# Cross-attention and feed-forward phase: how the attention probabilities are turned and split, where the roundings run, and the order of the work

### What is the reference?

```python
# x: rows of 512; 16 heads of 64; 77 context rows, so 16 * 77 = 1232 probabilities for each row
attn = softmax(qh @ kh.T * scale)                 # cross-attention
x = _layernorm(x + (attn @ vh) @ Wo + bo)         # "c"
h = layernorm(x, ln1_g, ln1_b)                    # "d", 512 wide
h = bitlinear(h, w1, b1)                          # rounds h to whole numbers in -128..127, 512 -> 2048
h = gelu(h)
h = layernorm(h, ln2_g, ln2_b)                    # "e", 2048 wide
h = bitlinear(h, w2, b2)                          # rounds again, 2048 -> 512
x = _layernorm(x + h)                             # "f"
```

### What does the change do?

- The probabilities stay in float32 in SBUF, and TensorE turns them: ten 128 x 128 squares by a product with the identity, in three groups (4, 4 and 2 squares) into PSUM banks 3 and 4. A ScalarE copy gathers the eight rests of 26 columns into a tile `rest` first. ScalarE writes the high halves from PSUM to `PT`, VectorE the low halves, one instruction each for a group. The DMA that turned `PT` is gone.
- The output bias enters the folded values: the first row of a tile `first` is one over the 77 columns of head 0, and a product of it with `bo` is added to block 0. The GpSimd addition `residual` is gone, and `xa` has four buffers.
- The two roundings (`d_round`, `hidden_round`) move from VectorE to ScalarE.
- One bank (`sum_bank`) serves both the output product and the second product of the feed-forward.
- The order of the stages on every engine is new, some stages lie one or two turns earlier or later, and the loop has one turn less. Of the list of VectorE, the last in the diff, only the new order is shown; the old one stands in the kernel before.

```diff
-FIRST_TURN, LAST_TURN = -2, 10
+FIRST_TURN, LAST_TURN = -2, 9
...
-            def turn_p(x):
-                if not on(x):
-                    return
-                if x == EACH:
-                    values_in(0)
-                sp.wait_ge(S["p_lo"], x * 2 + 2)
-                after(sp, "wo_full", x)
-                sp.dma_start(PT[:, :, :], pp[:, :, :].rearrange("p s n -> p (s n)"), transpose=True).then_inc(S["PT_in"], 16)
...
-            def residual(x):
-                if not on(x):
-                    return
-                pool.wait_ge(S[f"xa_in{x % 2}"], 16 * (x // 2 + 1))
-                after(pool, "c_sum", x - 2)
-                pool.tensor_tensor(x1b[:, x % 3, :], xa[:, x % 2, :], bo[:, :], ALU.add).then_inc(S["x1b_set"], 1)
...
-                divided(m - 2)
-                power_f(m - 9)
-                power_e(m - 5)
                 power_c(m - 3)
-                residual(m)
-                hidden_gain(m - 5)
+                hidden_bias(m - 5)
                 power_d(m - 3)
-                hidden_bias(m - 5)
+                power_f(m - 7)
                 biased(m - 3)
+                power_e(m - 4)
+                divided(m - 1)
+                hidden_gain(m - 4)
...
+                    if i == 0:
+                        pe.wait_ge(S["const_set"], 4)
+                        pe.wait_ge(S["bo_in"], 16)
+                        pe.matmul(dst[:, :], first[:, :], bo[:, :], start=True, stop=False)
                     if i < PAIRS:
-                        mm = pe.matmul(dst[:, :], VB[:, b, i, 0:P], wo[:, i, :], start=True, stop=True)
+                        mm = pe.matmul(dst[:, :], VB[:, b, i, 0:P], wo[:, i, :], start=(i > 0), stop=True)
...
+            def turn_p(x, gr):
+                if not on(x):
+                    return
+                dst = bank[3 + gr % 2]
+                if gr == 0:
+                    if x == 0:
+                        pe.wait_ge(S["const_set"], 4)
+                        pe.wait_ge(S["fold_lo"], 2 * KFOLDS + 2 * ROWS)
+                    pe.wait_ge(S["p_done"], x + 1)
+                if gr == 2:
+                    pe.wait_ge(S["p_rest"], x + 1)
+                after(pe, "p_lo", x * 3 + (0, -1, 1)[gr])
+                for n, i in enumerate(squares_of(gr)):
+                    tr = pe.transpose(dst[:, n * P:(n + 1) * P], pairs_of(x, i), ident[:, :])
+                tr.then_inc(S["p_T"], 1)
...
+                first_product(m - 4, 3)
+                scores(m, 1)
+                second_product(m - 6)
+                scores(m, 2)
                 output_product(m - 2)
-                scores(m, 0)
-                second_product(m - 6)
-                scores(m, 1)
-                first_product(m - 3, 0)
-                scores(m, 2)
-                first_product(m - 3, 1)
-                first_product(m - 3, 2)
-                first_product(m - 3, 3)
-                if m == 0:
-                    fold_values(1)
-                elif m == 1:
+                if m == 1:
                     for k in range(KD):
                         fold_keys(1, k)
                     fold_values(0)
+                turn_p(m - 1, 0)
+                if m == 0:
+                    fold_values(1)
+                scores(m + 1, 0)
+                first_product(m - 3, 0)
+                turn_p(m - 1, 1)
+                first_product(m - 3, 1)
+                turn_p(m - 1, 2)
+                first_product(m - 3, 2)
...
+            def p_rest(x):
+                if not on(x):
+                    return
+                if x == 0:
+                    act.wait_ge(S["const_set"], 4)
                 act.wait_ge(S["p_done"], x + 1)
-                if x == 0:
-                    act.wait_ge(S["const_set"], 2)
-                after(act, "PT_in", 16 * x)
-                for dst, src in zip(parts_of(0), pairs_of(pr[:, x % 2, :])):
-                    act.activation(dst, src, ACT.Copy, scale=PSCALE).then_inc(S["p_hi"], 1)
+                after(act, "p_T", x * 3)
+                act.activation(rest[:, :].rearrange("p (j m) -> p j m", j=PAIRS)[:, :, 0:PW - P],
+                               probs(x).rearrange("p (j m) -> p j m", j=PAIRS)[:, :, P:PW], ACT.Copy).then_inc(S["p_rest"], 1)
+            def p_high(x, gr):
+                if not on(x):
+                    return
+                n = len(squares_of(gr))
+                act.wait_ge(S["p_T"], x * 3 + gr + 1)
+                if gr == 0:
+                    after(act, "wo_full", x)
+                    if x == EACH:
+                        for i in range(2):
+                            at = slice(i * ROWS // 2, (i + 1) * ROWS // 2)
+                            act.dma_start(vw[:, :, at, :], vw_d[:, :, at, :]).then_inc(S[f"vw_in{i}"], 16)
+                act.activation(PT[:, gr * 4:gr * 4 + n, :].rearrange("p k t -> p (k t)"), bank[3 + gr % 2][:, 0:n * P],
+                               ACT.Copy, scale=PSCALE).then_inc(S["p_hi"], 1)
...
+            def d_round(x):
+                if not on(x):
+                    return
+                act.wait_ge(S["d_scale"], x + 1)
+                act.activation(hx[:, :], hx[:, :], ACT.Copy, scale=qs[:, 0:1], bias=MAGIC).then_inc(S["d_round"], 1)
...
+            def hidden_round(x):
+                if not on(x):
+                    return
+                hid = h1[:, x % 2, :]
+                act.wait_ge(S["h_scale"], x + 1)
+                act.activation(hid, hid, ACT.Copy, scale=qs[:, 1:2], bias=MAGIC).then_inc(S["h_round"], 1)
...
                 exponentials(m - 1)
-                f_normed(m - 9)
+                gelu(m - 4)
                 d_normed(m - 3)
-                gelu(m - 4)
                 squares(m - 4)
-                p_high(m - 1)
+                hidden_norm(m - 4)
+                d_round(m - 3)
                 d_whole(m - 3)
-                hidden_norm(m - 4)
-                c_normed(m - 2)
-                hidden_whole(m - 5)
-                x_high(m + 1)
-                if m == 0:
-                    fold_values_high(1)
-                elif m == 1:
+                hidden_round(m - 5)
+                p_rest(m - 1)
+                if m == 1:
                     for k in range(KD):
                         fold_keys_high(1, k)
                     fold_values_high(0)
+                p_high(m - 1, 0)
+                hidden_whole(m - 5)
+                p_high(m - 1, 1)
+                c_normed(m - 2)
+                if m == 0:
+                    fold_values_high(1)
+                x_high(m + 2)
+                f_normed(m - 7)
+                p_high(m - 1, 2)
...
-            def p_low(x):
-                if not on(x):
-                    return
-                for i, (dst, src, hi) in enumerate(zip(parts_of(1), pairs_of(pr[:, x % 2, :]), parts_of(0))):
-                    dve.wait_ge(S["p_hi"], x * 2 + i + 1)
-                    dve.scalar_tensor_tensor(out=dst, in0=src, scalar=PSCALE, in1=hi, op0=ALU.mult, op1=ALU.subtract).then_inc(S["p_lo"], 1)
+            def p_low(x, gr):
+                if not on(x):
+                    return
+                n = len(squares_of(gr))
+                dve.wait_ge(S["p_hi"], x * 3 + gr + 1)
+                dve.scalar_tensor_tensor(out=PT[:, ROWS + gr * 4:ROWS + gr * 4 + n, :].rearrange("p k t -> p (k t)"), in0=bank[3 + gr % 2][:, 0:n * P],
+                                         scalar=PSCALE, in1=PT[:, gr * 4:gr * 4 + n, :].rearrange("p k t -> p (k t)"),
+                                         op0=ALU.mult, op1=ALU.subtract).then_inc(S["p_lo"], 1)
...
                 hidden(m - 4, 1)
+                p_low(m - 2, 1)
+                hidden(m - 4, 2)
+                d_stats(m - 3)
+                hidden(m - 4, 3)
                 d_mean(m - 3)
+                p_low(m - 2, 2)
                 d_var(m - 3)
+                hidden_max(m - 5)
                 d_shift(m - 3)
                 exp_sums(m - 1)
+                e_mean(m - 4)
+                hidden_scale(m - 5)
+                f_added(m - 6)
                 d_gain(m - 3)
+                f_shift(m - 7)
+                x_low(m + 1)
+                d_bias(m - 3)
+                e_var(m - 4)
                 exp_inverse(m - 1)
                 d_max(m - 3)
+                e_shift(m - 4)
                 d_clip(m - 3)
                 if m == 0:
                     fold_values_low(1)
+                maxima(m, 1)
+                d_inverse(m - 3)
+                f_stats(m - 6)
+                d_scale(m - 3)
+                minus_maxima(m, 0)
+                maxima(m, 2)
+                c_added(m - 2)
+                c_stats(m - 2)
+                f_mean(m - 6)
+                c_mean(m - 2)
+                if m == 1:
                     for k in range(KD):
                         fold_keys_low(1, k)
                     fold_values_low(0)
+                p_low(m - 1, 0)
+                c_var(m - 2)
+                minus_maxima(m, 1)
+                f_var(m - 6)
```

(74 more changed lines are left out.)

60 lines of the change are left out of this document (3 added, 57 removed).

### What does the profiler show before the change?

How to read it: one execution, slowest core, us unless ns; L and a number is a source line. 1 busy time by engine, 2 the same in 40 slices (tenths; PEclk the granted TensorE clock), 3 DMA queues, 4 the chain that set the end, 5 groups by cost and what they waited for, 6 DMA issues and landing times. The chain is left out here.

```text
span 2685.6 us, 41930 instructions
## 1 busy us (share of the span) xinstructions
PE 2423.0 (90%) x14397; PEld 1361.1 (51%) x14450; DVE 2327.9 (87%) x4011; ACT 1759.8 (66%) x2740; POOL 1112.2 (41%) x1239
## 2 busy tenths in 40 slices
PE   7999999999999999999999999788787887878774
PEld 4555566566566566566566567444333333333331
DVE  7999788788789899888888886469999999999995
ACT  7886687587587587587577576246565656556563
POOL 1222333233233233233233333126666666666665
PEclk9999999999999999999999999899888888889887
DMA  6652442433334343332332242263334453333332
GB/s 195 184 188 93 153 146 96 147 137 111 106 127 143 126 158 135 126 134 91 120 122 74 100 157 77 79 190 72 77 66 82 76 118 79 69 81 71 75 65 61
DMA packets 294676, 302.42 MB, mean 113 GB/s; under 512 B 210624, under 2 KB 236352, under 8 KB 285504
## 3 DMA queue, kind: packets, MB, share of 16 engines
q1 hardware_dynamic: 294464, 299.74, 37.8%
HBM read 212.66 MB, written 36.70 MB: 93 GB/s over the span
## 5 line engine op out<-in xcount | busy, mean ns | idle before, releaser
L982 DVE SCALAR_TENSOR_TENSOR m_xbc<-m_raw,m_cw,m_xbc 128x512 f32<-128x512 f32 x960 | 810.7, 845 | 145.7 <-ACT m_xbc L753 122.9
L212 PE MATMUL m_pj<-m_xs,wide 128*128 128x512 f16 x1536 | 583.9, 380 | 0.8 <-ACT m_xbc L753 0.8
L213 PE MATMUL m_pj<-m_xs,wide 128*128 128x512 f16 x1536 | 583.3, 380 | 0.0
L214 PE MATMUL m_pj<-m_xs,wide 128*128 128x512 f16 x1536 | 583.1, 380 | 0.0
L410 POOL COPY m_tails<-m_raw 128x3 f32<-128x3 f32 x320 | 90.8, 284 | 748.1 <-ACT m_xbc L753 747.6
L1713 PE MATMUL a_bank<-wide,a_hqT 128*128 128x512 bf16 x487 | 165.2, 477 | 170.2 <-DVE a_h L2071 153.4
L752 ACT ACTIVATE m_raw<-m_pj 128x512 f32<-128x512 f32 x320 | 188.9, 590 | 193.7 <-PE m_pj L214 193.2
L758 ACT ACTIVATE m_xbc<-m_xbc 128x512 f32<-128x512 f32 x320 | 200.9, 628 | 74.7 <-DVE m_xbc L982 73.6
L753 ACT ACTIVATE m_xbc<-m_pj,m_cb,m_cw 128x512 f32<-128x512 f32 x320 | 246.7, 771 | 0.0
L214 PEld LDWEIGHTS m_pj<-m_xs,wide 128*128 128x128 f16 x1536 | 150.6, 98 | 182.0 <-issue 1.4
L212 PEld LDWEIGHTS m_pj<-m_xs,wide 128*128 128x128 f16 x1536 | 153.6, 100 | 161.2 <-issue 8.7
(11 more groups left out here) (232 smaller groups left out, 5713.4 us busy)
## 6 DMA issues: line engine op xcount, KB each, us to landing
wide<-parts SPq DMA_DIRECT2D x56, 1536.0 KB, 8.2
m_cumB<-cums SPq DMA_DIRECT2D x64, 512.0 KB, 3.8
m_ecB<-ecums SPq DMA_DIRECT2D x128, 128.0 KB, 3.0
parts<-wide SPq DMA_DIRECT2D x8, 1536.0 KB, 7.8
m_xin<-in_x SPq DMA_DIRECT2D x8, 1024.0 KB, 11.2
m_xr<-in_x SPq DMA_DIRECT2D x8, 1024.0 KB, 7.0
late<-in_w1T SPq DMA_DIRECT2D x16, 512.0 KB, 5.5
x<-m_xr SPq DMA_DIRECT2D x32, 256.0 KB, 2.0
```

The source lines that it names most:

```text
L212: eng.matmul(out, ahi(k), bhi(k), start=(k == 0), stop=False)
L213: eng.matmul(out, ahi(k), blo(k), start=False, stop=False)
L214: mm = eng.matmul(out, alo(k), bhi(k), start=False, stop=(k == n - 1))
L982: dve.scalar_tensor_tensor(out=acc, in0=raw[t % 2][:, k:k + T], scalar=cw[:, ch:ch + 1, k], in1=acc, op0=ALU.mult, op1=ALU.add).then_inc(S ...
```

### What were the times without the change?

| what | value |
|---|---|
| median of 3 runs | 2684.43 us |
| the profiled execution: its own time / its span | 2687.36 us / 2685.6 us |
| granted TensorE clock, mean over the span | 0.95 |
| busy over the span: TensorE (PE), VectorE (DVE), ScalarE (ACT), GpSimd (POOL) | 90%, 87%, 66%, 41% |
| busy from 2200 to 2400 us, in the second phase: PE, DVE, ACT, POOL | 158.33, 195.60, 119.29, 131.98 of 200 us |
| granted TensorE clock from 2200 to 2400 us | 0.87 |
| L1856, ScalarE over 128x2048 (mean of one) | 1908 ns |
| L1807, ScalarE, probabilities' high half, 128x1024 and 128x208 (mean of one) | 1041 and 365 ns |
| L1604, GpSimd, x plus output bias (mean of one) | 2112 ns |

### What did the forecast say?

The prediction took VectorE to set the pace of the second phase's turns before, with TensorE nearly equal after. Saving 3.5 us over 32 turns gave 2684 - 112 = 2572 us, between 2532 and 2628 us 8 times in 10.

### Did it help?

The kernel now needs 5.5% less time.

The kernel after takes 2538.45 us (median of 4 runs, 2536.97 to 2539.64), the one before 2685.77 us beside it. The ratio is 0.9451 (95% interval 0.9435 to 0.9467): 147 us faster. The profiled execution took 2536.97 us, its span is 2535.2 us.

The account below looks back on a forecast made before the run.

Parts of the forecast that it names:

- That VectorE set the pace and the change takes its load away: Second phase, steady turns: VectorE busy 26.96 of 27.6 us; roundings and SBUF low halves leave it, PSUM low halves come.
- That the large rounding was mostly a wait: VectorE's rounding of the hidden layer: 4.87 us a turn, mostly a wait, since it takes 1.29 us in the drain.
- VectorE is left with 20.8 us: VectorE's load in a turn: 27.0 - 4.9 - 0.5 - 2.7 + 1.9 = 20.8 us.
- TensorE rises to 23.5 us: TensorE's load in a turn: ten float32 turns a chunk add about 2.1 us to 21.46, at clock 0.88.
- one or two us from the clock: TensorE in a turn: with fewer gaps the clock may rise and take back one or two us.
- A turn of 24.1 us: Steady turn of the second phase after the change: 24.1 us, 3.5 us less than before.
- The wait on top of them: Steady turn: VectorE and TensorE nearly equal; five engine changes inside one fixed order should leave some wait.
- The bank that two products share: Rival: shared bank and in-order chain make every turn wait, 28.6 us, total 2716 us; slower by over 0.2%: chance 0.06.
- ScalarE and GpSimd: Loads in a turn: ScalarE from 16.5 to about 20 us with roundings, gather and PSUM reads; GpSimd loses 2.1 us.
- A saving over 32 turns, with two small products more in the start: Whole kernel: 3.5 us saved over 32 turns, 112 us; start gains two small products, end changes little.

### Why was the prediction right, and where its sizes were off?

**The outcome and its cause.** The change makes the kernel 147 us faster (2685.77 to 2538.45 us). The main cause is VectorE: it set the turn, and much of its time in a turn was waiting, inside its instructions, for GpSimd's. The rounding of the hidden layer took 4.87 us beside GpSimd's multiplication and takes 1.29 us where GpSimd is idle, 3.6 us of waiting; gain and bias of 512 columns took 2.30 and 1.59 us and now take 0.68 and 0.69, 2.5 us more. The turn fell by 6.3 us. In the kernel before, with the two roundings moved to ScalarE and nothing else, the time was 2596.03 us, 89.6 us less. With two more swaps in the lists of GpSimd and VectorE, which keep gain and bias apart from GpSimd's work, it was 2553.67 us, 42 us more of gain. All the rest of the change (turning on TensorE, low halves from PSUM, the bias in the values' product, the rest of the order) is worth the last 15 us, net, taken in this order: the traces show the turn 1.17 us shorter (22.55 to 21.38), 30 us over 26 turns, the end 6 us shorter, and the start 19 us longer. The pieces do not add in any order: in the kernel after, the roundings back on VectorE cost 29 us at a quiet place and 92 us at a busy one. VectorE's busy time in a turn fell from 26.96 to 18.61 us, 8.35: about 6.1 of it is this waiting, 1.8 the roundings' own work (1.29 and 0.48), and 0.9 the low halves (2.66 to 1.76 us). Of these, 208 columns had taken longer (1.45 us) than 1024 (1.22), a wait again: the shortest of them in the same trace took 0.37 us. So about 7.2 us of the turn before was waiting. (The lengths add up to 8.8 and not 8.35; neighbours in the timelines overlap by up to 0.1 us, and the rest of the difference was not traced.)

**That VectorE set the pace and the change takes its load away: right.** VectorE was busy for 26.96 of a turn of 27.6 us. In the new kernel with only the roundings put back, at the place where GpSimd is busy, the time was 2630.75 us, 92 us more.

**That the large rounding was mostly a wait: right**, and its 1.29 us in the last 46 us of the kernel before, where GpSimd no longer runs beside it, was the sign of it. Moving it from a busy to a quiet place in the new kernel, nothing else, took the time from 2630.75 to 2567.84 us.

**"VectorE is left with 20.8 us": too high; it was 18.61.** This is the term that was furthest off. The prediction treated the rounding as a wait and left gain and bias at the lengths of before, 2.3 us against 1.6 for two like instructions over the same 512 columns. That difference alone was a sign that they waited too. Without the 2.5 us of waiting the sum would have been 18.3 us.

**"TensorE rises to 23.5 us": too high; it was 21.04.** It added 2.1 us to a busy time read at a granted clock of 0.88. In the new turn the clock is 1.00, that is, all of it at the upper of its two levels (1.2 and 2.4 GHz). The old kernel with the roundings on ScalarE and gain and bias apart shows what the clock gave back: without the ten turns TensorE is busy there for 19.41 us of a turn at 1.00, in place of 21.46 at 0.88. And ten turns cost 1.1 us, not 2.1: four follow each other in 0.44 us (the busy time rises by 1.6, since it counts the ends that overlap with what follows). The prediction named one or two us from the clock as a possible return and did not put it into the sum.

**"A turn of 24.1 us": 21.38.** The loads of both engines from which it was worked out were too high. The wait on top of them, in the passage from engine to engine, was right in kind and size: 0.6 us were forecast. With the ten turns issued twice TensorE was busy for all of the 21.8 us of the turn, and the time was only 16 us longer; 21.8 less the 1.1 us that were added is 20.7, so TensorE needs some 0.6 us less than the 21.3 us of after's steady turn. What sets that turn is a chain between ScalarE and VectorE: from 2200 to 2300 us TensorE has 1.5 us of the chain that ended last. The bank that two products share, which the prediction named as the strongest way to a slower kernel, costs TensorE about 0.2 us a turn (3.9 us in 17 waits from 2000 to 2400 us).

**ScalarE and GpSimd.** ScalarE was forecast at about 20 us a turn and is busy for 19.18. GpSimd was to lose the 2.1 us of its addition and lost 3.6 (18.29 to 14.68), since its instructions had waited for VectorE's too: the division took 2.69 us before and 2.25 in after, the addition in the normalisation 1.72 and 1.27. Both took these shorter times in the old kernel too, once gain and bias were kept apart from GpSimd's work.

**A saving over 32 turns, with two small products more in the start: wrong, and it hid part of the error.** 26 steady turns saved 162.8 us and the end 6.3, but the sixth division comes 18.7 us later. By the traces that is one early load of x, which is issued 28 us later, behind loads of weights, and holds ScalarE for 24.88 us; no run tested it. So a saving of 6.3 us a turn became 150 us of span and not 32 x 6.3 = 200. With 3.5 us a turn over 32 turns, 112 us, the forecast of 2572 us came out 34 us too high, inside the range of 2532 to 2628 us, near its lower end. That is in part luck: a turn 6.3 us shorter, counted over 32 turns as the prediction counts, would have given 2484 us, outside the range. The two errors, too small a saving in a turn and too many turns with no loss at the start, went against each other.

**What turning on TensorE brings.** In the old kernel, with the rounding moved out of GpSimd's way, the low halves of the probabilities, read from two operands in SBUF, took 2.29 + 4.67 us in place of 1.22 + 1.45, and the kernel was slower than before (2718.49 us). From PSUM the same work takes 0.67 to 0.69 us for 512 columns in all three kernels that turn on TensorE with one issue of each turn, wherever it stands beside GpSimd's work. The timelines of after show it, VectorE's instructions first (L2002 low halves, L2102 hidden layer, both with one operand in PSUM) and GpSimd's addition, which runs until 2202.29 us, beside the whole of the first and the beginning of the second:

```profile
2200.10 0.68 DVE L2002 SCALAR_TENSOR_TENSOR a_PT<-a_bank,a_PT 128x512 f16<-128x512 f32 x1
...
2201.96 0.73 DVE L2102 SCALAR_TENSOR_TENSOR a_h<-a_bank,late,a_b 128x512 f32<-128x512 f32 x1
...
2202.70 0.39 DVE L2002 SCALAR_TENSOR_TENSOR a_PT<-a_bank,a_PT 128x256 f16<-128x256 f32 x1
```

```profile
2197.75 4.54 POOL L1616 TENSOR_TENSOR a_h<-a_h,a_n 128x2048 f32<-128x2048 f32 x1
```

This freedom is what the turning adds: one collision less to arrange. It was not needed for most of the gain. The old kernel with the roundings on ScalarE and gain and bias apart, 15 us slower than after, still had such waits: 1.45 us for 208 columns of the low halves and 2.09 us for the low half of x, which takes 0.68 in after. How the last 15 us split between the turning and the other parts was not run.

**Beside the Trainium skill.** The Trainium skill, page "SBUF — State Buffer", section "Who interferes with whom", says that a VectorE instruction with two SBUF inputs, or in a mode that uses both ports, and a GpSimd instruction that reads SBUF lock each other out for a whole instruction, while a VectorE instruction with at most one SBUF input outside those modes is not touched. The runs agree: 1.29 against 4.71 us for the rounding, 0.68 against 2.30 to 2.56 us for the gain, and 0.67 to 0.69 us for 512 columns of low halves from PSUM in the kernel after and in both with the roundings put back.

### What carries over to other kernels?

When one instruction has two lengths in a trace, or two like instructions over the same shape differ, lay the timelines of VectorE and GpSimd side by side: a VectorE instruction that is long in one place and short in another, and ends shortly after the end of one of GpSimd (0.2 to 1.1 us here), has probably waited for it. Count that wait apart from the work, for every such instruction, and when one is moved, ask which neighbour slides into its place: the move of a single list entry turned a wait of 3.6 us into 4.3 us more of waiting elsewhere (6.96 us of low halves in place of 2.67). Moving such work to ScalarE, or reading one operand from PSUM, ended the matter here. And TensorE's load has to be taken at the clock of the new turn, 1.00 here, not at the 0.88 of the old one. Last, the busiest engine need not be the one that sets the turn: issuing its extra work twice shows how much slack it has.

### What did the runs show of the hardware that was not expected?

- The wait goes both ways. In the old kernel with the large rounding moved ahead of the low halves, GpSimd's multiplication took 5.48 us where it takes 4.55 in after: by the order of the ends, VectorE's first low half waited for GpSimd's addition (end 2225.20 us), ran while the multiplication was held up, and the second waited for the multiplication (end 2230.64 us) and ended at 2230.88 us. In the steady turns of the kernel before, GpSimd's addition of the output bias took 2.11 us, and 1.27 in its first chunks; in the turn it starts while the low halves run (2208.14 us, 0.2 us behind them).
- Two swaps of neighbouring list entries, with no work moved between engines, were worth 65 us; the move of one entry past three others, by itself, cost 31 us.
- Ten float32 turns of 128 x 128 squares hold TensorE for 1.1 us at a granted clock of 1.00, though the groups of instructions give 0.27 us for one, because they overlap.
